# Later bank waits in an attention step, the order of the last down chunk, and who adds the last rows of a feed-forward pass

## The edit

Three edits. In an attention, the wait for the bank of an S tile that VectorE masks moves from the place of the mask products to just before the first score product into that bank; the waits of T tiles and of S tiles masked by TensorE stay. In a feed-forward pass, the last chunk makes its two low-rank products first and its eight output products behind them, with a semaphore of their own for the low-rank sums (the other chunks keep their order). For the last batch of each feed-forward pass, GpSimd adds tiles 0 and 2 and VectorE tiles 1 and 3, behind its four scalings; tiles 2 and 3 are scaled into another buffer, so that their scalings wait for no addition.

```diff
@@ -502,10 +502,16 @@
                     slots_taken = [0]
                     turns_taken = [0]
 
-                    def take(use):
+                    def take(use, wait=True):
                         n = slots_taken[0]
                         assert SLOT_USES[n] == use
                         slots_taken[0] += 1
+                        if wait:
+                            wait_until_free(use)
+                        return room(use)
+
+                    def wait_until_free(use):
+                        n = SLOT_AT[use]
                         if n >= 6:
                             kind, b, i = SLOT_USES[n - 6]
                             if kind == "S":
@@ -516,7 +522,6 @@
                                 pe.wait_ge(evac, b * 12 + i + 1)
                             else:
                                 pe.wait_ge(x_added, b * NT + i + 1)
-                        return room(use)
 
                     def take_turn(use):
                         n = turns_taken[0]
@@ -598,7 +603,8 @@
 
                     def masks(b, p, part, turned, h):
                         if p is not None:
-                            dst, o, w = take(("S", b, head_unit(p, part, h))), (3 * P, 2 * P, P)[part], (1, 2, 1)[part]
+                            dst = take(("S", b, head_unit(p, part, h)), wait=not masked_by_vector(p))
+                            o, w = (3 * P, 2 * P, P)[part], (1, 2, 1)[part]
                             if not masked_by_vector(p):
                                 pe.matmul(dst[:, o:o + w * P], ident_b[:], tri[:, S - P:S - P + w * P], start=True, stop=False,
                                           skip_group_check=True)
@@ -624,6 +630,8 @@
                                 if p is not None:
                                     n, r = quad(b, p // 2), (2 * (p % 2) + h) * HW
                                     dst = room(("S", b, head_unit(p, part, h)))
+                                    if masked_by_vector(p) and at == 0:
+                                        wait_until_free(("S", b, head_unit(p, part, h)))
                                     t = pe.matmul(dst[:, o:o + w], q1[r:r + ROWS_S, n % 2, i * P:(i + 1) * P],
                                                   k_t[r:r + ROWS_S, n % 3, 0:w],
                                                   start=(masked_by_vector(p) and at == 0),
@@ -1220,6 +1228,8 @@
             y_ready = sem("y_ready")
             y_scaled = sem("y_scaled")
             x_added = sem("ffn_x_added")
+            x_added_late = sem("ffn_x_added_by_vector")
+            td_ready = sem("td_ready")
             stored = sem("stored")
             w_in = sem("next_weights_loaded")
             w_maxed = sem("next_weights_max")
@@ -1244,6 +1254,9 @@
                 return bank[4 + WHERE[unit] % 3]
 
             width = chunk_width
+
+            def scaled(b, i):
+                return hid[:, i % 2, :] if b == B - 1 and i >= 2 else scaled_out[:, i % 2, :]
 
             def slot(b, c):
                 return (b * NC + c) % 2
@@ -1270,7 +1283,10 @@
                             sp.dma_start(out_v[:, b * NT:(b + 1) * NT, :], x_v[:, b * NT:(b + 1) * NT, :])\
                                 .then_inc(stored, 16)
                         for n in range((B - 1) * NT, B * NT):
-                            sp.wait_ge(x_added, n + 1)
+                            if n % 2 == 0:
+                                sp.wait_ge(x_added, (B - 1) * NT + n % NT // 2 + 1)
+                            else:
+                                sp.wait_ge(x_added_late, n % NT // 2 + 1)
                             sp.dma_start(out_v[:, n, :], x_v[:, n, :]).then_inc(stored, 16)
                         sp.wait_ge(stored, 16 * (B - 1 + NT))
 
@@ -1333,10 +1349,18 @@
                             pe.wait_ge(low_ad_done, 1)
                         if c == 0 and b >= 1:
                             pe.wait_ge(y_scaled, b * NT)
+                        if c == NC - 1:
+                            low_rank_down(b, c).then_inc(td_ready, 1)
                         for i in range(NT):
                             for hs in (h_hi, h_lo):
-                                pe.matmul(bank[i][:], hs[0:w, s, i * P:(i + 1) * P], dn[0:w, c, :],
-                                          start=(c == 0 and hs is h_hi), stop=False)
+                                t = pe.matmul(bank[i][:], hs[0:w, s, i * P:(i + 1) * P], dn[0:w, c, :],
+                                              start=(c == 0 and hs is h_hi), stop=False)
+                        if c < NC - 1:
+                            t = low_rank_down(b, c)
+                        t.then_inc(down, 1)
+
+                    def low_rank_down(b, c):
+                        w, s = width(c), slot(b, c)
                         if c >= 1:
                             pe.matmul(TD_BANK[0:3 * RANK, :], low_ad[0:w, c, 0:3 * RANK], h_lo[0:w, s, :],
                                       start=False, stop=False)
@@ -1345,7 +1369,7 @@
                         if c == 0:
                             t = pe.matmul(TD_BANK[0:3 * RANK, :], low_ad[0:w, c, 0:3 * RANK], h_lo[0:w, s, :],
                                           start=False, stop=False)
-                        t.then_inc(down, 1)
+                        return t
 
                     def low_rank_out(b):
                         pe.wait_ge(td_lo, b + 1)
@@ -1388,7 +1412,7 @@
                         act.copy(t4[:, g, :], ring(("t", b, g))[:]).then_inc(t_hi, 1)
 
                     def high_td(b):
-                        act.wait_ge(down, b * NC + NC)
+                        act.wait_ge(td_ready, b + 1)
                         act.copy(td4[:], TD_BANK[:]).then_inc(td_hi, 1)
 
                     def silu(b, c):
@@ -1476,9 +1500,14 @@
                         for i in range(NT):
                             n = b * NT + i
                             dve.wait_ge(y_ready, n + 1)
-                            if n >= 2:
+                            if n >= 2 and not (b == B - 1 and i >= 2):
                                 dve.wait_ge(x_added, n - 1)
-                            dve.tensor_tensor(scaled_out[:, i % 2, :], bank[i][:], sd[:], ALU.mult).then_inc(y_scaled, 1)
+                            dve.tensor_tensor(scaled(b, i), bank[i][:], sd[:], ALU.mult).then_inc(y_scaled, 1)
+                        if b == B - 1:
+                            dve.wait_ge(y_scaled, B * NT)
+                            for i in (1, 3):
+                                xt = x[:, (b * NT + i) * D:(b * NT + i + 1) * D]
+                                dve.tensor_tensor(xt, xt, scaled(b, i), ALU.add).then_inc(x_added_late, 1)
 
                     def hidden(b, c):
                         w, s = width(c), slot(b, c)
@@ -1563,11 +1592,11 @@
                             .then_inc(down_cast, 1)
 
                     def add_out(b):
-                        for i in range(NT):
+                        for i in range(0, NT, 2) if b == B - 1 else range(NT):
                             n = b * NT + i
                             pool.wait_ge(y_scaled, n + 1)
                             xt = x[:, n * D:(n + 1) * D]
-                            pool.tensor_tensor(xt, xt, scaled_out[:, i % 2, :], ALU.add).then_inc(x_added, 1)
+                            pool.tensor_tensor(xt, xt, scaled(b, i), ALU.add).then_inc(x_added, 1)
 
                     for c in range(2):
                         cast_down(c)
```

## What the kernel has to compute

```python
def attention(x):                  # 32 heads of 16; A also clips and norms q and k and adds ALiBi
    scores = einsum('bqhd,bkhd->bhqk', q, k) * 16 ** -0.5     # causal
    probs = softmax(where(causal, scores, -inf))
    return einsum('bhqk,bkhd->bqhd', probs, v) @ Wout.T

def qlinear(x, q, scale, A, Bm):
    w = (q - 7.5) * (scale * 0.005)[:, None]
    return x @ w.T + 0.02 * (x @ A @ Bm)

def ffn(x):                        # 512 -> 1376 -> 512, low-rank part of rank 32
    h = silu(qlinear(x, gate...)) * qlinear(x, up...)
    return qlinear(h, down...)
```

## Baseline

| | |
|---|---|
| median of 3 executions | 2009.8 us (2009.27 to 2014.1) |
| the profiled execution's own time | 2013.4 us |
| its span in the trace | 2011.6 us |
| TensorE matmuls busy | 1868.5 us (93%) |
| VectorE busy | 932.1 us (46%) |
| ScalarE busy | 814.0 us (40%) |
| GpSimd busy | 145.6 us (7%) |
| mean granted TensorE clock | 0.991 |

### Its profile

The page is one execution under the profiler, slowest core; times in us unless marked ns, Lnnn a source line. Parts: engine busy times, 40 slices in busy tenths (PEclk is TensorE's granted clock), DMA queues, the critical chain, the costliest instruction groups (busy, mean ns, idle before and its releaser), DMA issues. The chain is left out here.

```text
span 2011.6 us, 31249 instructions
## 1 busy us (share of the span) xinstructions
PE 1868.5 (93%) x12737; PEld 984.1 (49%) x12737; DVE 932.1 (46%) x2459; ACT 814.0 (40%) x1472; POOL 145.6 (7%) x157
## 2 busy tenths in 40 slices
PE   6999999999999999999988999998999999999998
PEld 2444444444444446556544444444444444565564
DVE  6864464455355244344317605624542562443332
ACT  3554454455445432222325534544453554322221
POOL 2000000000000031011030100100000000210000
PEclk8999999999999999999999999999999999999999
DMA  5000000000000242000010000000000013300000
GB/s 187 18 1 1 1 1 2 1 1 1 1 1 27 44 131 75 1 1 0 1 32 1 1 1 1 1 1 1 1 1 1 1 33 75 107 22 1 22 21 22
DMA packets 47102, 42.37 MB, mean 21 GB/s; under 512 B 14512, under 2 KB 35504, under 8 KB 46704
## 3 DMA queue, kind: packets, MB, share of 16 engines
q1 hardware_dynamic: 46960, 40.36, 6.9%
HBM read 35.31 MB, written 5.05 MB: 20 GB/s over the span
## 5 line engine op out<-in xcount | busy, mean ns | idle before, releaser
L791 ACT ACTIVATE probs<-banks 128x512 f32<-128x512 f32 (+1 forms) x768 | 362.1, 523 | 246.3 <-PE banks L637 246.2
L627 PE MATMUL banks<-k_t,scaled_out 31*128 31x512 f32 (+3 forms) x2048 | 384.1, 470 | 0.0
L637 PE MATMUL banks<-q,k_t 32*128 32x512 f32 (+3 forms) x2048 | 384.1, 470 | 0.0
L925 DVE TENSOR_REDUCE qp<-banks 128x1 f32<-128x512 f32 (+3 forms) x512 | 220.3, 483 | 300.7 <-PE banks L627 300.6
L921 DVE CUSTOM_DVE_ANT_0 banks<-banks,tri 128x512 f32<-128x512 f32 (+3 forms) x512 | 239.0, 518 | 128.0 <-PE banks L627 128.0
L1319 PE MATMUL banks<-x_hi,gu 128*128 128x512 f16 (+1 forms) x704 | 268.5, 381 | 0.0
L1319 PE MATMUL banks<-x_lo,gu 128*128 128x512 f16 (+1 forms) x704 | 266.8, 379 | 0.0
L611 PE MATMUL banks<-tri_t,ident_b 128*128 128x128 bf16 (+1 forms) x768 | 181.7, 242 | 28.6 <-DVE qp L921 24.9
L627 PEld LDWEIGHTS banks<-k_t,scaled_out 31*128 31x128 f32 x2048 | 168.0, 184 | 78.0 <-issue 21.4
L1487 DVE SCALAR_TENSOR_TENSOR hid<-banks,scale_gu,hid 128x512 f32<-128x512 f32 (+1 forms) x88 | 65.9, 748 | 248.2 <-PE banks L1325 244.1
L637 PEld LDWEIGHTS banks<-q,k_t 32*128 32x128 f32 x2048 | 168.0, 184 | 12.1 <-issue 5.4
(11 more groups left out here) (170 smaller groups left out, 2245.2 us busy)
## 6 DMA issues: line engine op xcount, KB each, us to landing
wide<-in_gate_q_t SPq DMA_DIRECT2D x20, 256.0 KB, 3.1
wide<-in_up_q_t SPq DMA_DIRECT2D x20, 256.0 KB, 3.5
wide<-in_down_q_t SPq DMA_DIRECT2D x20, 256.0 KB, 4.2
x<-in_Wqkv_t SPq DMA_DIRECT2D x4, 768.0 KB, 9.1
x<-in_x SPq DMA_DIRECT2D x1, 3072.0 KB, 11.2
out<-x SPq DMA_DIRECT2D x3, 1024.0 KB, 4.3
wide<-gate_up_b_parts SPq DMA_DIRECT2D x8, 352.0 KB, 5.6
x<-in_x SPq DMA_DIRECT2D x1, 1024.0 KB, 5.7
```

The source lines that it names most:

```text
L627: t = pe.matmul(dst[:, o:o + w], q1[r:r + ROWS_S, n % 2, i * P:(i + 1) * P], k_t[r:r + ROWS_S, n % 3, 0:w], start=(masked_by_vector(p) and ...
L637: t = pe.matmul(dst[:, o:o + w], k_t[r:r + ROWS_T, n % 3, j * P:(j + 1) * P], q2[r:r + ROWS_T, n % 2, S - w:S], start=False, stop=last, sk ...
L791: act.activation(probs[:, (b * PAIRS + p) % 3, h, o:o + w], room(("T", b, head_unit(p, part, h)))[:, 0:w], ACT.Exp).then_inc(p_ready, 1)
L925: t = dve.tensor_reduce(top, src[:, o:o + w], AX.X, ALU.max, negate=True)
```

## Forecast, written ahead of the run

The prediction took TensorE to bound the kernel (matmuls busy 93% of the span), standing still for other engines where the change acts. Its sum was 2009.8 - 11 (attention) - 6 (feed-forward ends) = 1992.8, say 1993 us, range 1986 to 2002.

## On the chip

Run time went down by 0.67%.

The changed kernel took 1998.76 us (median of 4 executions, 1997.58 to 1999.44) against 2011.95 us for the kernel before (4 executions, 2009.27 to 2015.43). The ratio is 0.9933, 95% interval 0.9914 to 0.9952: 13 us faster. More executions later (the last experiment) gave 0.9945 (0.9923 to 0.9966).

The account below looks back on a forecast made before the run.

Parts of the forecast that it names:

- The attention term: Attentions: moving the wait for VectorE's maximum wins 0.12 to 0.14 us in each of 90 waits, counted as 11 us.
- one event of the timeline: Second part of one attention pair: mask at about 270.0 instead of 270.14, products at about 270.2, 0.14 us won.
- The wait for the low-rank sums: Two feed-forward ends: the wait for the split sums, 1.40 us each, goes because eight output products run meanwhile; 2.8 us together.
- The shared additions: Two feed-forward ends: GpSimd keeps two of four additions, VectorE ends at about 2007.1 instead of 2008.73; 1.6 us more each.
- The way to slower: Attentions: the wait pulls four score products apart by 0.1 us in 192 parts, 19 us lost, about 2023 us; slower 0.04.
- the forecast's own starting point: Whole kernel before the change: the time of 2009.8 us from which the forecast subtracted its gains.

Follow-up runs that it names:

- the last experiment: The changed kernel with no edit, run again: median 1998.26 us (6 executions) against 2011.42 us (11 executions) for the kernel before, ratio 0.9945.

## Looking back

### Why the prediction was right, and which terms were too large

The forecast was 1993 us (1986 to 2002), and the kernel took 1998.76 us. The direction was right, and so were the three places of gain. Two of the three terms of the sum were too large, one of them because it took VectorE to have room where it had none.

**The main cause.** In the attentions the mask product of a turned tile, which needs only ScalarE's exponential, no longer stands behind a wait for VectorE's maximum. With that edit alone, the steps of the vector-masked pairs 5 to 11 became 0.08 to 0.12 us shorter each (odd steps 7.00 to 6.92 us, even ones 9.29 to 9.17 us), and all steps together 7.0 us over the launch (7.2 in the profile of the whole change). "At an equal clock" means here that 67 executions of all kernels were fitted with parallel lines of span against mean granted TensorE clock: so compared, that kernel was 6.4 us faster than the kernel before, plus or minus 0.9. The edits at the feed-forward ends alone gave 4.5 us in the trace and 3.8 us, plus or minus 1.0, at an equal clock.

**The attention term: 11 us forecast, 7.2 measured.** The estimate took the 90 waits that the wait list showed (24.9 us) and gave each 0.12 to 0.14 us, from one event of the timeline. It was right that only the mask product, and not the wait, leaves the loop. It went wrong in three places.
- It let the mask start 0.06 us behind the end of the exponential and the products 0.20 us behind the mask. Measured, these are 0.12 us (the mask comes 0.66 us behind the start of two exponentials that take 1.08 us together, so the first ends at about 0.54) and 0.21. The part got 0.08 us shorter, not 0.14.
- It took one event to stand for all. Of the 90 waits only 56 are like the one that it read (0.21 us, second part of steps 5 to 11): at 0.08 us they make 4.5 us. 24 are waits of 0.34 us in the third part of the even steps, and worth 0.04 us or nothing. The other ten, 5.0 us of the 24.9, lie in step 4, which gave 1.4 us, 1.2 of it in two batches. Step 3, whose waits are not among the 90, gave another 0.6.
- It took every wait to be alone. In the third part of the even steps, the wait of 0.34 us gave back 0.23 us at the score products, but 0.04 us at the next wait. There the output products need a bank whose maxima VectorE had not finished (idle 0.47 us ahead of their weight load, where it had been 0.33). In batches without output products the transposes wait for VectorE's normalised values instead (0.47 us where it had been 0.29), and nothing of the 0.23 us is left. With one more reduction put on VectorE there, which lengthened its chain by 0.16 us, these steps got 0.15 to 0.17 us longer, and the odd steps stayed. So VectorE paces the even steps. Its being busy 46%, from which the prediction concluded that it had room, said nothing on this: the chain from a product over the maximum to the release of the bank is long, while the engine rests between chains.

**The wait for the low-rank sums: 2.8 us forecast, 2.9 measured.** From the last product for the hidden units to the first product with the low-rank table it is now 7.10 us where it was 8.34 at the first of the two ends, and 5.22 where it was 6.85 at the second: 1.24 and 1.63 us. The eight output products cover the split, as forecast. The match is in part luck: the forecast took the listed idle time of 1.40 us at each end. At the first end 0.17 us of it stayed; at the second TensorE had sent nothing for 1.80 us, which is more than the list counts.

**The shared additions: 3.2 us forecast, 1.6 measured** (1.3 at the end of the first pass, 0.3 at the end of the launch), for two reasons. First, VectorE's addition took 1.29 us and not 0.69: it began at 1991.82, with GpSimd's addition running to 1992.55, and ended 0.56 us behind that one. VectorE's next addition, of the same shape and with GpSimd at rest, took 0.68. With VectorE's addition taking one operand from PSUM instead of SBUF, both of its additions together took 1.29 us, and the two ends came 0.58 and 0.54 us earlier. The Trainium skill, page "SBUF — State Buffer", section "Who interferes with whom", says that a VectorE instruction with two inputs in SBUF contends with a GpSimd instruction that reads SBUF; its section "Summary: rules for kernel authors" adds that the second one to issue is blocked until the first finishes. By that rule, the trace agrees: GpSimd's addition, issued first, kept its 1.26 us, and VectorE's ended behind it. Second, at the end of the launch the additions finished 1.37 us earlier, but the stores behind them didn't keep up. Before, the last additions were 1.22 us apart and each store of 256 KB went out alone. After, the stores of tiles 1, 2 and 3 went out within about 1 us, the additions having ended at about 1993.1, 1992.6 and 1993.7, and SyncE sends them in the order of the tiles. The windows of the kernel after (us; busy time of the engines in the order PE, PEld, DVE, ACT, POOL; granted clock, DMA share, GB/s) show the DMA engines full for 2 us on end:

```profile
1993.60:1994.00 0.40, 0.00 (x0) 0.00 (x0) 0.11 (x1) 0.00 (x0) 0.00 (x0) 0.63 0.08 31
1994.00:1994.40 0.40, 0.00 (x0) 0.00 (x0) 0.00 (x0) 0.00 (x0) 0.00 (x0) 0.50 0.95 353
1994.40:1994.80 0.40, 0.00 (x0) 0.00 (x0) 0.00 (x0) 0.00 (x0) 0.00 (x0) 0.50 1.05 389
...
1995.60:1996.00 0.40, 0.00 (x0) 0.00 (x0) 0.00 (x0) 0.00 (x0) 0.00 (x0) 0.50 1.02 389
1996.00:1996.40 0.40, 0.00 (x0) 0.00 (x0) 0.00 (x0) 0.00 (x0) 0.00 (x0) 0.50 0.14 46
```

From the last addition to the end of the span it had been 2.89 us (2008.73 to 2011.62); now it is 3.94 (1993.71 to 1997.65). No run spaced the stores out again, so that they are the whole of this difference is read from the trace, not tested.

**The way to slower that it named** (waits between four score products that run side by side pull them apart, 2023 us) did not come. In part three the second bank's products do start 0.07 us behind the first's (269.73 and 269.66). With both waits put ahead of all four, steps 5 to 11 stayed within 0.01 us and steps 3 and 4 together cost 0.9 us over the launch: the waits between are no loss, and a small gain.

**What the sum left out.** By the traces the three terms come to 11.7 us, and at an equal clock ten executions of the changed kernel gave 11.5, plus or minus 0.9. That is also what the forecast's own starting point gives: 2009.8 less 1998.76 is 11.0 us, so the forecast was off by 6 us because 17 us were expected and some 11 came. The first comparison showed 13.2 us between the medians, since the kernel before had come to 2011.95 us by then, and the profiled spans 13.9; the difference goes with how long TensorE ran at 1.2 instead of 2.4 GHz in these executions (mean granted clock 0.994 against 0.991 in the profiled pair). In the profile of before, steps 12 and 13 of three batches hold such stretches, and the two steps together take 1.4 us more in each of these batches than in the kernel after. Whether the change itself alters how often they come stays open: the attention edit alone had a lower mean clock (0.990) than the kernel before (0.993), the whole change a higher one (0.994).

### What to carry to other kernels

A bank wait that is only moved is worth at most the work that can pass it, and only up to the next wait for the same engine, which stands hidden behind the first (0.23 us won here, 0.04 kept); sort the waits of a list by their length and place, and follow one of each kind in the timeline to the start of the next stage before multiplying by their number. Measure a gain from the start of one product to the start of another, and not by idle time from a modelled end. When additions are shared between VectorE and GpSimd, leave one of VectorE's operands in PSUM (1.29 us became 0.69 here), and look whether the stores behind can take the tiles at the new pace. Where launches scatter by more than the effect, compare the lengths of repeated steps in the traces, and launches at an equal granted clock.

### What the runs showed that was not expected

- The executions of one kernel on one core differed by 10.5 us (2008.00 to 2018.53 us for the kernel before), most of it along the granted clock: 1.04 us for each 0.001. By an estimate from these numbers, 0.001 less in the mean over 2000 us is 4 us at half clock, in which a TensorE that is always busy would lose 2 us; about half of that showed in the time.
- Attention steps that hold no such stretch and that an edit left alone repeated to 0.02 us across kernels and chips, so that changes of 0.03 us in a step could be read from single profiles.
- The addition on VectorE that GpSimd's held up shows in the trace as a longer instruction (1.29 us), with no idle time before it. Nothing in the list of waits points to it.
